# Own order of phases for each engine, and 1/sum as exp(-ln(sum)) on ScalarE in the second layer

## The chip, the cores and the metric

The kernel runs on one core of one Trainium2 chip. The metric is the device time of one execution in microseconds (us). A core has five engines with queues of their own, which meet only at semaphores: TensorE (PE, matrix products, with its weight loads listed apart as PEld), VectorE (DVE), ScalarE (ACT), GpSimd (POOL) and SyncE (SP, which here issues all DMA transfers).

## The reference

Sixteen batches of 512 tokens by 256 features pass through four graph layers. After each layer the input is added and the sum normalised: `x = layernorm(x + layer(x, adj))`.

- Layer 0: one attention head with 128 features; scores are leaky(f_i + g_j), masked by `adj`, softmaxed and applied to `h`; `h` itself is the other half of the output.
- Layer 1: eight heads of 32 features, `softmax(mask(q k^T / sqrt(32))) v`, and a projection. This is the layer that the change calls the second.
- Layer 2: messages, `deg * (x Wi + b) + adj (x Wj)`.
- Layer 3: four attention heads of 256 features of layer 0's kind with ELU, a fifth such attention over their 1024 joined features, a feed-forward pair and a layer norm with gain and offset.

## The kernel before

Tokens lie as four tiles of 128 on the partitions. All weights stay in SBUF; per batch only `x` (twice, once transposed) comes in and the result goes out, through SP. Products of layers that need full precision are sums of three products of split values (`product3`, L585).

The work of one batch is cut into 149 phases in six streams: `pre` (layer 0 up to its masked exponentials), `mid` (rest of layer 0, layers 1 and 2), `second` (scores of the second group of four heads of layer 1), `back` (layer 3 up to the exponentials), `att` (layer 3's attention, feed-forward) and `tail` (last two norms). In one step `pre` works on batch i+2, `mid` and `second` on i+1, `back` and `att` on i, `tail` on i-1 (`AHEAD`). The string `TURNS` is an order of the 149 phases written out by hand: each letter is a stream, each number how many of its next phases follow. `both` (L318) walks that one order on every engine: each engine's program holds its own part of a phase at the phase's place. An engine runs its program strictly in order, so an instruction that waits for another engine holds back whatever stands behind it.

The phases that the prediction names, with what the engines do in them:

- `h0`, `g0`, `fb0`, `ab0` (pre): product with W, spread of g and f over the partitions, masked exponentials of layer 0. `a0`: its attention; `stats0`, `norm0`: its layer norm; `x1`: transposes of the result.
- `q g`, `v`: projections of layer 1. `mx g t p`: two heads' scores for the row maxima (PE L659, DVE L1167). `mr g`: maxima turned to rows (PE L667, ACT drains them). `st g t`: four heads' transposed scores (PE L709 to L717), four exponentials (ACT L928). `pv g t`: values and row sums (PE L728, L734). `on g`: 1/sum and the product with it (DVE L1218, L1221, `weighted`). `w`: projection (PE L772). `stats1`, `norm1`, `x2` follow.
- `mj`, `mi`, `am`, `stats2`, `norm2`: layer 2 and its norm; `x3`: transposes (back).
- `wh h j`: a head's values. `g3 h`: spread of g and f; DVE takes masked row maxima (L1136, four passes). `fb h`: spread of f less the maxima. `ab h j`: sum (DVE L1154), exponential (ACT L894), mask (POOL L503). `a3 h t`: attention of one token tile (PE L641), then 1/sum, ELU (DVE L1330, ACT L984, DVE L1322 and L1325). `ht h k`: transposes (PE L579, ACT drains). `val t`: the fifth head's values (PE L837). `f`, `e`: feed-forward. `stats3`, `norm3` (which adds `beta`, prepared by GpSimd), `stats4`, `norm4`.

The eight PSUM banks are given out in the order of the phases: a fill takes the bank that has rested longest, and PE waits until that bank's last user has been moved out (`free`). The scores of one `st` take four banks, a `top` bank is held from `fb h` to `ab h 3`. SBUF buffers that are shared by streams have their own waits: `o_t` holds the group's 1/sum, then the weighted output, then layer 2's sums.

## Time and profile before

| | |
|---|---|
| median of 3 runs | 2961.26 us (2958.54 to 2962.87) |
| the profiled execution | 2961.92 us, span 2960.1 us |
| PE, DVE, ACT, POOL busy | 87%, 68%, 37%, 26% |
| mean granted TensorE clock | 0.933 |
| HBM read, written | 25.30 MB, 8.39 MB |

The span is the time from the first to the last instruction of the program. A row of the waits says which instruction waited for which, the total in us, how often, and the longest. A row of the timeline gives start and length in us, the engine, the line, what it writes and reads, shapes, and in brackets the idle time before it with what ended that. A row of the groups gives the number of instructions, busy us, mean ns of one, and the idle time ahead of them.

### The profile page before, as it was taken

How to read it: one execution, taken by the hardware profiler on the slowest of the kernel's cores; microseconds unless marked ns; L12 is line 12 of the kernel's file. 1: busy time of each engine (PE TensorE's matmuls, PEld its weight loads, DVE VectorE, ACT ScalarE, POOL GpSimd, SP SyncE). 2: the span in 40 equal slices, each digit the busy share in tenths (PEclk: the TensorE clock that was granted, in tenths of full speed). 3: DMA queues.
4: the chain of work that ended last, by engine and by line, in shares of the span. 5: the costliest groups of instructions: out<-in, count | busy, mean ns of one | idle time of the engine just before them, and what ended most of it. 6: DMA issues, size and time to landing. Idle time of an engine off the chain costs nothing. (4 is left out here: it accounts for less than half of the span.)

```text
span 2960.1 us, 48908 instructions
## 1 busy us (share of the span) xinstructions
PE 2573.2 (87%) x18308; PEld 1877.1 (63%) x18308; DVE 2020.4 (68%) x5474; ACT 1082.8 (37%) x2017; POOL 770.7 (26%) x640
## 2 busy tenths in 40 slices
PE   5789889898989989889898889989889898989976
PEld 3465757666576665757666576665757666576664
DVE  5775866848577585866849577584866849577473
ACT  1234343333434334343333524334343333524331
POOL 1021422213232231412213232231412213232231
PEclk8889999999999999999999999999999999999997
DMA  5000000000000000000000000000000000000000
GB/s 165 8 8 1 22 1 15 8 8 15 1 15 8 15 8 1 22 1 15 8 8 15 1 15 8 15 8 1 22 1 15 8 8 15 1 8 8 1 8 8
DMA packets 30632, 38.92 MB, mean 13 GB/s; under 512 B 2624, under 2 KB 24000, under 8 KB 30400
## 3 DMA queue, kind: packets, MB, share of 16 engines
q1 hardware_dynamic: 30400, 35.79, 4.0%
q8 instruction: 150, 2.46, 0.3%
q14 instruction: 82, 0.67, 0.1%
HBM read 25.30 MB, written 8.39 MB: 11 GB/s over the span
## 5 line engine op out<-in xcount | busy, mean ns | idle before, releaser
L503 POOL TENSOR_TENSOR exp_b<-exp_b,edge_t 128x512 int32<-128x512 int32 x320 | 402.7, 1277 | 1123.6 <-ACT exp_b L894 1122.7
L641 PE MATMUL bank<-vals_b,exp_b 128*128 128x257 f32 x2560 | 626.1, 392 | 41.3 <-POOL exp_b L503 26.3
L641 PEld LDWEIGHTS bank<-vals_b,exp_b 128*128 128x128 f32 x2560 | 472.0, 192 | 171.7 <-POOL exp_b L503 50.7
L894 ACT ACTIVATE exp_b<-exp_b,vals_b 128x512 f32<-128x512 f32 x320 | 224.2, 724 | 419.8 <-DVE exp_b L1154 419.8
L1167 DVE CUSTOM_DVE_ANT_0 bank<-bank,edge_bias 128x512 f32<-128x512 f32 x512 | 338.2, 721 | 10.8 <-PE bank L659 10.5
L984 ACT ACTIVATE h_sb<-bank,rden_g_b 128x256 f32<-128x256 f32 x320 | 151.5, 474 | 525.0 <-DVE rden_g_b L1330 525.0
L1136 DVE CUSTOM_DVE_ANT_0 picked<-bank,edge_bias 128x512 bf16<-128x512 f32 x384 | 241.6, 684 | 93.6 <-PE bank L611 93.4
L928 ACT ACTIVATE exp_a<-bank 128x512 f32<-128x512 f32 x512 | 263.0, 601 | 89.6 <-PE bank L717 89.6
L1322 DVE TENSOR_SCALAR h_sb<-h_sb 128x256 f32<-128x256 f32 x320 | 107.8, 337 | 219.3 <-ACT h_sb L984 219.3
L491 POOL TENSOR_TENSOR rstd_a<-var_eps_a,neg_half 128x4 f32<-128x4 f32 x48 | 50.8, 1059 | 749.4 <-DVE var_eps_a L1102 749.4
L875 ACT ACTIVATE vals_b<-bank 128x512 f32<-128x512 f32 (+2 forms) x224 | 105.9, 481 | 371.4 <-PE bank L837 282.3
L837 PE MATMUL bank<-wo_sb,ht_all 128*128 128x260 f32 x1024 | 235.3, 386 | 0.8 <-ACT ht_all L875 0.8
L1154 DVE SCALAR_TENSOR_TENSOR exp_b<-below_b,vals_b,bank 128x512 f32<-128x512 f32 x320 | 225.9, 740 | 0.8 <-PE bank L611 0.6
L837 PEld LDWEIGHTS bank<-wo_sb,ht_all 128*128 128x128 f32 x1024 | 194.8, 191 | 42.5 <-issue 13.6
L709 PE MATMUL bank<-qk 32*128 32x512 f32 x1536 | 136.0, 458 | 71.6 <-ACT exp_a L928 65.1
L1330 DVE RECIPROCAL rden_g_b<-bank 128x1 f32<-128x1 f32 x320 | 52.0, 163 | 197.6 <-PE bank L641 197.6
L1218 DVE RECIPROCAL o_t<-bank 128x512 f32<-128x512 f32 x32 | 107.4, 3358 | 84.5 <-PE bank L734 84.5
L728 PE MATMUL bank<-exp_a,vals_a 128*32 128x512 f32 x1024 | 160.8, 700 | 3.7 <-DVE max_c L1167 1.8
L1325 DVE SCALAR_TENSOR_TENSOR h_sb<-bank,rden_g_b,h_sb 128x256 f32<-128x256 f32 x320 | 154.8, 484 | 11.3
L585 PE MATMUL bank<-wh_hi,xu_hi 128*128 128x256 f32 (+1 forms) x512 | 155.9, 304 | 7.1 <-ACT vals_a L875 4.8
L659 PE MATMUL bank<-qk 32*128 32x512 f32 x512 | 125.8, 501 | 41.3 <-DVE h_sb L1325 16.4
L709 PEld LDWEIGHTS bank<-qk 32*128 32x128 f32 x1536 | 71.8, 201 | 139.9 <-issue 129.5
(174 smaller groups left out, 4851.0 us busy)
## 6 DMA issues: line engine op xcount, KB each, us to landing
x_t<-in_x_t SPq DMA_DIRECT2D x16, 512.0 KB, 3.8
xa<-in_x SPq DMA_DIRECT2D x16, 512.0 KB, 4.0
out<-h_sb SPq DMA_DIRECT2D x16, 512.0 KB, 2.9
edge_tiles<-xb SPq DMA_DIRECT2D x16, 128.0 KB, 6.0
exp_b<-in_adj SPq DMA_DIRECT2D x1, 1024.0 KB, 7.7
edge_t<-in_adj_t SPq DMA_DIRECT2D x1, 1024.0 KB, 10.0
wo_sb<-in_L_gnn_W_out SPq DMA_DIRECT2D x1, 1024.0 KB, 8.3
ht_all<-in_L_gnn_W_heads SPq DMA_DIRECT2D x8, 128.0 KB, 5.1
```

The costliest lines, as they stand in the source:

```text
L503: pool.tensor_tensor(high_exp(idx, j).bitcast(I32), high_exp(idx, j).bitcast(I32), edge_t[:, j, :], ALU.mult)\
L585: last = pe.matmul(dst, lhs[a](k), rhs[z](k), start=k == 0 and i == 0, stop=k == ks - 1 and i == 2)
L641: last = pe.matmul(bank(key)[:, i * width:(i + 1) * width], high_exp(idx, c)[:, t * P:(t + 1) * P], vals[:, c, 0:width], start=c == 0, sto ...
L709: pe.matmul(bank(("st", g, t, hh))[:], qk_of[g][k_part][at, t * P:(t + 1) * P], qk_of[g][q_part][at, :], start=i == 0, stop=False)
L728: last = pe.matmul(bank(("o", g))[at, :], vals_a[:, t, h * D1:(h + 1) * D1], exp1(g, t, hh), start=t == 0, stop=t == T - 1)
L837: last = pe.matmul(bank(key)[:, 0:F + 4], ht_all[:, c, t * P:(t + 1) * P], wo3_sb[:, c, :], start=c == 0, stop=c == H3 * KF - 1)
L894: act.activation(high_exp(idx, j), high_exp(idx, j), ACT.Exp, bias=f_and_g(idx)[2][:, j:j + 1])\
L928: act.activation(exp1(g, t, hh), bank(key)[:], ACT.Exp, scale=SCALE1).then_inc(emptied(key), 1)
L1136: dve.tensor_tensor_reduce(picked[:, t % 2, :], bank(key)[:], edge_bias[:, t, :], 1.0, START_MAX, ALU.add, ALU.max, r["g_max"][:, t:t + 1] ...
L1154: dve.scalar_tensor_tensor(high_exp(idx, j), below_row(idx), f_and_g(idx)[3][:, j:j + 1], bank(("top", idx))[:], ALU.max, ALU.add)\
L1167: dve.tensor_tensor_reduce(bank(key)[:], bank(key)[:], edge_bias[:, t, :], 1.0, START_MAX, ALU.add, ALU.max, max_c[:, g, t, hh:hh + 1]).th ...
L1325: dve.scalar_tensor_tensor(h_sb[:, t, :], bank(key)[:, 1:F + 1], row["b"]["rden_g"][:, t:t + 1], h_sb[:, t, :], ALU.mult, ALU.max).then_in ...
```

## The change

Each of the four computing engines gets an order of its own over the same 149 phases; within a stream the order of phases stays. SP walks TensorE's order, and the PSUM banks are given out in TensorE's order too. The 1/sum of layer 1 leaves VectorE: ScalarE gets a part in phase `on g`, which takes the logarithm of the row sums from PSUM into `o_t`, waits for that, and takes exp(-1 times it) in place; VectorE keeps the multiplication. ScalarE's Ln waits for the last row sum of the group and, as the buffer's earlier users stand on other engines, for the projections and layer norm of the batch before. At the start ScalarE loads the table `natural_log_exp_and_others`.

```diff
@@ -20,9 +20,20 @@
 
 AT_ONCE = {"mx": 2, "st": 4}
 STREAMS = {"p": "pre", "m": "mid", "s": "second", "b": "back", "a": "att", "t": "tail"}
-TURNS = ("b2 t m3 t b2 m b2 m b t m b t b m3 b6 m2 a3 b m2 a m2 b2 s b2 a b a m b s b a m s a s2 a2 m s2 b s b2 s a2 m b3 m3 b2 a "
-         "m a m s m b2 a b m a b m a m b m a2 m a3 m a m a m a p m2 a m2 a m a m b p m2 b2 m b2 m b p m a4 m p a m a p m a2 p2 a "
-         "p a")
+TURNS = {
+    "tensor": ("b2 t m t m b4 m p m b2 t b5 m b2 m a b m2 b a m a b a m b2 s a m b m3 b a2 m a m a m s a t s m s p "
+           "a s m s m b s m2 b m b3 s2 m b a b2 s m a2 m a m b m a m b m b m a m2 a2 b m a2 b m a m a b m2 a p "
+           "a3 m a b p m b m2 p b2 m a4 m a b p a b m a m a p m p a2"),
+    "vector": ("b2 t m t m b m b5 m t p b3 m b t b3 m2 b3 a m a m a2 m b2 a s m3 a m2 b m a m a2 s a s m s m s m s "
+           "b2 s m b m3 b3 a s b a s m2 a m a b2 m s a m b a b p b m a b3 m a m3 a4 m a3 m a m2 a p m a b6 p m "
+           "p m p m a2 m a2 m a m2 a2 p a p m a2"),
+    "scalar": ("b3 t b t b3 m p b m b m3 b4 t m b2 a b m2 b m a2 b a2 m s m2 b2 m3 s b2 a2 s m a2 m a s m2 a p m b "
+           "m4 b s m s b s2 b2 a b2 s2 b a2 m a m b m a b m b2 m t m2 b m2 b m a2 m a3 p a m2 a2 m a4 b4 m b2 "
+           "p m4 a p a m a2 p m a4 p2 m a2"),
+    "gpsimd": ("b2 t a b t m b2 m2 b3 t b4 m b3 m a b m3 b m b m a m4 a m s b t p b a s m b m b m a b m s a2 s m "
+           "a2 m s m a p m3 a b s2 m b s a b2 a m a2 m s2 b m3 b a m2 b a2 p a b a b a2 m2 b2 m a b2 a2 m a m "
+           "a m b a2 b2 a2 b m2 a b m2 b a m p a p2 m2 a m p a p a"),
+}
 
 
 AHEAD = {"pre": 2, "mid": 1, "second": 1, "back": 0, "att": 0, "tail": -1}
@@ -224,12 +235,17 @@
         phases["att"] += [("f", 0), ("f", 1), ("e", 0), ("e", 1)]
 
 
-        merged, left = [], {s: list(p) for s, p in phases.items()}
-        for turn in TURNS.split():
-            s = STREAMS[turn[0]]
-            for _ in range(int(turn[1:] or 1)):
-                merged.append((s, left[s].pop(0)))
-        assert not any(left.values()), left
+        def in_turns(turns):
+
+            merged, left = [], {s: list(p) for s, p in phases.items()}
+            for turn in turns.split():
+                s = STREAMS[turn[0]]
+                for _ in range(int(turn[1:] or 1)):
+                    merged.append((s, left[s].pop(0)))
+            assert not any(left.values()), left
+            return merged
+
+        merged = {engine: in_turns(turns) for engine, turns in TURNS.items()}
 
         fills = {("pre", "g0"): [("g", 0)], ("pre", "fb0"): [("below", 0), ("top", 0)], ("mid", "v"): ["v0", "v1"]}
         for n in (1, 2):
@@ -270,7 +286,7 @@
         for g in range(G1):
             held_until["o", g] = held_until["sum", g] = ("on", g)
         uses, place, stream_of, resting, held = [], {}, {}, list(range(8)), {}
-        for s, phase in merged:
+        for s, phase in merged["tensor"]:
             for key in fills.get((s, phase), ()):
                 uses.append(key)
                 stream_of[key], place[key] = s, resting.pop(0)
@@ -315,12 +331,12 @@
                     return [moved(old, batch)]
             return []
 
-        def both(streams, begin):
+        def both(engine, streams, begin):
             def step(i):
                 at = {s: streams[s](i + ahead) for s, ahead in AHEAD.items()
                       if s in streams and 0 <= i + ahead < B}
                 now = {s: advance(stream, s, "start") for s, stream in at.items()}
-                for s, phase in merged:
+                for s, phase in merged[engine]:
                     if s in now and now[s] == phase:
                         now[s] = advance(at[s], s, phase)
                 assert not any(now.values()), now
@@ -453,7 +469,7 @@
                 sp.wait_ge(*after(b, sig.value("norm_b", (4, T - 1))))
                 sp.dma_start(out[b].rearrange("(t p) f -> p t f", p=P), h_sb[:]).then_inc(stored, 16)
 
-            both({"pre": pre_stream, "mid": mid_stream, "tail": tail_stream}, begin)
+            both("tensor", {"pre": pre_stream, "mid": mid_stream, "tail": tail_stream}, begin)
             sp.wait_ge(stored, 16 * B)
 
         @block.gpsimd
@@ -551,7 +567,8 @@
                 yield "stats4"
                 root(b, 4)
 
-            both({"pre": pre_stream, "mid": mid_stream, "back": back_stream, "att": att_stream, "tail": tail_stream}, begin)
+            both("gpsimd", {"pre": pre_stream, "mid": mid_stream, "back": back_stream, "att": att_stream,
+                             "tail": tail_stream}, begin)
 
         @block.tensor
         def _(pe):
@@ -857,11 +874,13 @@
                                              f2_sb[:, k, :], start=k == 0, stop=k == KF - 1)
                     last.then_inc(filled(key), 1)
 
-            both({"pre": pre_stream, "mid": mid_stream, "second": second_stream, "back": back_stream,
+            both("tensor", {"pre": pre_stream, "mid": mid_stream, "second": second_stream, "back": back_stream,
                   "att": att_stream}, begin)
 
         @block.scalar
         def _(act):
+            act.preload_act_table_set("natural_log_exp_and_others")
+
             def begin(i):
                 if i == -AHEAD["mid"]:
                     act.wait_ge(loaded["mid"], 16 * n_loads["mid"])
@@ -927,6 +946,14 @@
                             act.wait_ge(*count)
                         act.activation(exp1(g, t, hh), bank(key)[:], ACT.Exp, scale=SCALE1).then_inc(emptied(key), 1)
 
+                def one_over_sums(g):
+                    for count in highest(b, product_of(("sum", g)), *[product_of(f"w{j}", -1) for j in range(2)],
+                                         sig.value("norm_2", T - 1, -1)):
+                        act.wait_ge(*count)
+                    act.activation(o_t[:, g, :], bank(("sum", g))[:], ACT.Ln).then_inc(emptied(("sum", g)), 1)
+                    act.wait_ge(*after(b, moved(("sum", g))))
+                    act.activation(o_t[:, g, :], o_t[:, g, :], ACT.Exp, scale=-1.0).then_inc(sig.raised("one_over_sums", g), 1)
+
                 yield "q", 0
                 high_qk(b, 0)
                 yield "v"
@@ -939,6 +966,8 @@
                         for p in parts["st"]:
                             yield "st", g, t, p
                             exps1(g, t, p)
+                    yield "on", g
+                    one_over_sums(g)
                 yield "x2"
                 for k in range(KF):
                     high(b, ("x", 2, k), xt_hi[:, k, :])
@@ -999,7 +1028,7 @@
                     yield "f", m
                     drain(b, f"f{m}", fs_t[:, m, :], ACT.Relu, bias=fb1_c[:, m:m + 1])
 
-            both({"pre": pre_stream, "mid": mid_stream, "second": second_stream, "back": back_stream,
+            both("scalar", {"pre": pre_stream, "mid": mid_stream, "second": second_stream, "back": back_stream,
                   "att": att_stream}, begin)
 
         @block.vector
@@ -1214,9 +1243,7 @@
                     low(b, ("x", 1, k), xt_lo[:, k, :], xt_hi[:, k, :])
 
                 def weighted(g):
-                    dve.wait_ge(*after(b, product_of(("sum", g))))
-                    dve.reciprocal(o_t[:, g, :], bank(("sum", g))[:]).then_inc(emptied(("sum", g)), 1)
-                    for count in highest(b, moved(("sum", g)), product_of(("o", g))):
+                    for count in highest(b, sig.value("one_over_sums", g), product_of(("o", g))):
                         dve.wait_ge(*count)
                     dve.tensor_tensor(o_t[:, g, :], bank(("o", g))[:], o_t[:, g, :], ALU.mult).then_inc(emptied(("o", g)), 1)
 
@@ -1370,7 +1397,7 @@
                 yield "norm4"
                 norm(b, 4, "b", h_sb, h_sb, "norm_b", lambda t: (4, t))
 
-            both({"pre": pre_stream, "mid": mid_stream, "second": second_stream, "back": back_stream,
+            both("vector", {"pre": pre_stream, "mid": mid_stream, "second": second_stream, "back": back_stream,
                   "att": att_stream, "tail": tail_stream}, begin)
     return sig.seen
 
```

## Rows read from the trace of the kernel before

**Rows 1.** The page: busy time, share, count; granted clock in 40 slices.

```profile
PE 2573.2 (87%) x18308; PEld 1877.1 (63%) x18308; DVE 2020.4 (68%) x5474; ACT 1082.8 (37%) x2017; POOL 770.7 (26%) x640
...
PEclk8889999999999999999999999999999999999997
```

**Rows 2.** Line L772: count, ns min/median/max, first and last start.

```profile
L772 PE MATMUL bank<-wo_sb,o_t x256: 378/380/632, 127.1 to 2781.7; 128*128 128x256 f32 x128
```

**Rows 3.** One period: length, busy PE, PEld, DVE, ACT, POOL, clock, DMA, GB/s.

```profile
1177.40:1355.20 177.80, 157.16 (x1139) 114.78 (x1138) 124.23 (x336) 67.16 (x125) 48.05 (x39) 0.94 0.03 10
```

**Rows 4.** PE's waits over the span: total us, times, longest.

```profile
PE bank L579 <- DVE xa L1107: 72.6, 46, 4.0
PE bank L709 <- ACT exp_a L928: 65.1, 36, 3.9
PE bank L641 <- POOL exp_b L503: 26.3, 49, 3.0
...
PE bank L659 <- DVE h_sb L1325: 16.4, 30, 0.9
...
PE bank L846 <- ACT ht_all L875: 13.3, 16, 0.8
...
PE bank L659 <- DVE qk L1089: 11.3, 16, 2.4
```

**Rows 5.** Timeline of DVE around one reciprocal of group 0.

```profile
1316.54 3.36 DVE L1218 RECIPROCAL o_t<-bank 128x512 f32<-128x512 f32 x1 [0.36 <-PE bank L734]
...
1320.54 0.74 DVE L1154 SCALAR_TENSOR_TENSOR exp_b<-below_b,vals_b,bank 128x512 f32<-128x512 f32 x1
...
1323.96 0.74 DVE L1154 SCALAR_TENSOR_TENSOR exp_b<-below_b,vals_b,bank 128x512 f32<-128x512 f32 x1
```

**Rows 6.** Timeline of ACT in the same stretch.

```profile
1324.73 0.72 ACT L894 ACTIVATE exp_b<-exp_b,vals_b 128x512 f32<-128x512 f32 x1 [2.34 <-DVE exp_b L1154]
1325.36 2.04 ACT L928 ACTIVATE exp_a<-bank 128x512 f32<-128x512 f32 x4
```

**Rows 7.** Timeline of PE in the same stretch.

```profile
1320.68 2.00 PE L641 MATMUL bank<-vals_b,exp_b 128*128 128x257 f32 x8
1326.57 1.65 PE L709 MATMUL bank<-qk 32*128 32x512 f32 x12 [3.89 <-ACT exp_a L928]
...
1333.27 0.97 PE L709 MATMUL bank<-qk 32*128 32x512 f32 x12
```

**Rows 8.** Groups of instructions over the span, shapes kept apart.

```profile
L503 POOL TENSOR_TENSOR exp_b<-exp_b,edge_t 128x512 int32<-128x512 int32 x320 | 402.7, 1277 | 1123.6 <-ACT exp_b L894 1122.7
L1167 DVE CUSTOM_DVE_ANT_0 bank<-bank,edge_bias 128x512 f32<-128x512 f32 x512 | 338.2, 721 | 10.8 <-PE bank L659 10.5
L928 ACT ACTIVATE exp_a<-bank 128x512 f32<-128x512 f32 x512 | 263.0, 601 | 89.6 <-PE bank L717 89.6
...
L894 ACT ACTIVATE exp_b<-exp_b,vals_b 128x512 f32<-128x512 f32 x320 | 224.2, 724 | 419.8 <-DVE exp_b L1154 419.8
...
L875 ACT ACT_TABLE_LOAD x1 | 1.3, 1283 | 0.7 <-PEq L1400 0.7
```

**Rows 9.** Timelines of DVE (three rows) and POOL (one).

```profile
1234.96 3.27 DVE L1107 TENSOR_SCALAR xa<-xa,mv_a,rstd_a 128x256 f32<-128x256 f32 x4
...
1240.89 0.68 DVE L1136 CUSTOM_DVE_ANT_0 picked<-bank,edge_bias 128x512 bf16<-128x512 f32 x1
...
1365.52 1.38 DVE L1107 TENSOR_SCALAR xa<-xa,mv_a,rstd_a 128x256 f32<-128x256 f32 x4 [1.12 <-POOL rstd_a L491]
...
1235.12 2.64 POOL L498 TENSOR_TENSOR xbb<-xb,beta_bc 128x512 f32<-128x512 f32 x2 [1.99 <-DVE h_sb L1363]
```

**Rows 10.** The chain that ended last: start, us, line; two phases of 12 products.

```profile
2792.50 3.12 PE bank L585 x24
```

## The prediction

> **What bounds the kernel now.** I read the page first: TensorE (PE) is busy 87% of the span, VectorE (DVE) 68%, and PE's granted clock is below full in nearly every slice [rows 1]. So PE is the engine to count on, in its stalls as much as in its work. The projection `w` comes once a batch; its first and last matmuls are 2654.6 us apart [rows 2], 15 periods of 177.0 us. In one such window PE is busy 157.2 of 177.8 us [rows 3]: over 20 us of each period PE does nothing. The list of PE's waits says where [rows 4], divided by 16 batches: 4.5 us where `x1` waits for VectorE's first layer norm, 4.1 us where a tile of scores (L709) waits for ScalarE's exponentials, 1.6 us for GpSimd's masks of the third layer (L503), 1.0 and 0.7 us where `mx` waits for VectorE, 0.8 us ahead of `f0`. Every other wait is under 1.1 us a batch. What the change is worth is what becomes of these.
>
> The profiled execution took 2961.9 us (span 2960.1), against a median of 2961.3 us: I work from 2961.9.
>
> **Part 1, the reciprocal.** The 4.1 us have one origin, seen in three timelines. On VectorE the reciprocal of 128x512 starts at 1316.54 and lasts 3.36 us; behind it in program order stand the sums of head 3, `ab 3 0` at 1320.54 and `ab 3 1` at 1323.96 [rows 5]. ScalarE's queue has the exponential of `ab 3 1` ahead of the four of the score tile `st 1 0`, so these start at 1325.36 only [rows 6], though PE had left that tile for an `a3` tile at 1320.68 [rows 7]. PE's next score tile needs two of those banks, and PE idles 3.89 us until 1326.57; its first 12 matmuls then take 1.65 us, where the same 12 take 0.97 us at 1333.27. The clock was at its lower level, and that reaches over the rest of the tile, a transpose and the next `pv`: I put it at 2.1 us (0.7 read, the rest in proportion).
>
> After the change VectorE keeps only the multiplication there, `st 1 0` stands ahead of `ab 3 *` in ScalarE's order, and the other order of fills leaves one bank of `st 1 0` to wait for, with an `a3` tile (2.0 us [rows 7]) on PE in between. Taken: -6.0 us a batch; bounds -6.0 and, if only the idle time goes, -3.9. VectorE is relieved of 2 x 3.36 us a batch. The second reciprocal of each batch stands over `val 0` of PE, and L772 is not among PE's long waits: worth 0.
>
> What is added: two activations of 128x512 a group. Ln reads PSUM; nearest is the exponential from PSUM at 0.60 us, from SBUF 0.72 [rows 8]. With the hand-over between them, taken 1.5 us a pair, bounds 1.2 to 1.8. ScalarE is busy about 37%, so the work hides; its place in the queue is part 4.
>
> **Part 2, the start of a step.** `x1` waits because `norm0` comes late on VectorE and slowly: four `tensor_scalar` of 128x256 take 3.27 us at 1234.96, against 1.38 for the same four at 1365.52 [rows 9]. GpSimd's 2.64 us `beta` addition starts at 1235.12, beside the slow ones. The Trainium skill, "SBUF — State Buffer", section "Who interferes with whom", gives the reason: a `tensor_scalar` in a two-port mode and a GpSimd instruction want one pair of ports, and the second blocks for the whole of the first. The trace agrees with 3.27 beside 1.38; by the rule any of the new order's `tensor_scalar`s that meets a mask can lose 1.28 us, a cost of unknown sign.
>
> In the new VectorE order `norm0` comes behind head 0's `wh` and `g3`: the mask pass of four times 0.68 us (some 3 us with its small steps) is now ahead of it. GpSimd's `beta` addition then ends beside `a0` and `stats0`, and `norm0` should run in 1.4. PE gets `h0`, `fb 0`, both `wh 1` and `g3 1` ahead of `q 0`. VectorE does much the same work in this stretch either way and PE is behind it, so the stall moves from `x1` to the spreads of `g3 0` and `fb 0` and shrinks by the faster norm: -1.9 us. Bounds: -4.5 (it all goes) and +3.0 (the mask pass delays `x1` with nothing beside it).
>
> **Part 3, maxima and feed-forward.** `mx 1 0` had ht, two `wh 2` (1.56 us each [rows 10]) and `mr 0` between it and `q 1`; now fourteen phases with three `a3` tiles. The waits for `qk` and for `h_sb` should go, -1.7 us [rows 4]. Against it `mr 0` follows the last maxima with one `a3` tile between: two maxima of 0.72 us [rows 8] and a copy less that tile, +0.8 with the queue; net -0.9 (bounds -1.7 and 0). `f0` now has `am 1` ahead of it: -0.8 (bounds -0.8, 0).
>
> **Part 4, what the new order adds.** ScalarE's program has Ln of group 0 ahead of all four exponentials of head 2 (`ab 2 0` to `ab 2 3`), although PE comes to that last row sum after `fb 2`. So these exponentials, ready on VectorE's side earlier, stand behind an instruction that waits for PE; behind them wait GpSimd's masks, and behind those `a3 2 0`. From the last sum on: 1.5 (pair), 0.7 (first exponential), four masks of 1.28 us [rows 8] and 0.2 for the hand-overs, 7.5 us. PE has a transpose, two `wh 3` and `mr 1` (4 us by rows 10) and three quarters of `a3 2 0` (1.4): 2.1 us idle. In group 1 `ab 3 3` alone is behind: 1.5 + 0.7 + 1.28 + 0.3 against a transpose (0.4) and 1.4: 2.0. The lower clock cost 2.1 us after an idle of 3.89; after half of that I take 0.6 each. Together +5.3 us; bounds 0 (those sums are late anyway) and +11.1 (no part of `a3` beside it, 3.5 and 3.4 idle, 2.1 of clock each). Two smaller ones: `val 0` follows `ht 3 1` with 0.2 us of work between, and `x2` no longer stands between `val 3` and `g3 4`: together +1.4, bounds 0 and +2.5.
>
> On GpSimd the `fb2` addition and two masks now stand ahead of `stats2`'s root, so `norm2` starts later; PE has `f 1`, `e 0` and `e 1` ahead of `x3`, and I count 0. SP follows TensorE's order: the load behind `h0 1`, the store behind `norm4` and the load behind `mi 1` move, each with tens of phases until its user: 0.
>
> **Sum.** -6.0 - 1.9 - 0.9 - 0.8 + 5.3 + 1.4 = -2.9 us a batch. The stretches before and after the 15 periods hold one more batch in pieces, so 16 times: -46 us, 2916 us. All bounds at their best: -13.0 a batch, -208 us; at their worst +12.7, +203.
>
> **The rivals.** *The new waits don't come* (chance 0.25): the exponentials of heads 2 and 3 are late by VectorE in any case, part 4 with its two smaller ones costs 0 and the rest stays: -9.6 a batch, 2808 us. For it: GpSimd's L503 already waits long for ScalarE, and PE's present waits for L503 are short. Against: by my reading VectorE has the four sums some 5 us before ScalarE may take them.
>
> *ScalarE's queue takes the place of the reciprocal* (0.19, slower): Ln waits for PE's last sum, and `a3 2 0` and `a3 3 0` idle 3.5 and 3.4 us with 2.1 us each for the lower clock, +11.1 in place of +5.3. It decides from 8.2 us a batch on; here it makes +2.9 a batch, 3008 us. For it: the order as written. Against: PE could have 2 us more work beside each than I count.
>
> *The step's start eats it* (0.08, within 0.2%): the mask pass ahead of `norm0` makes part 2 cost 1.0 instead of giving 1.9: 2962 us.
>
> *Tables reload* (0.04, slower): if Ln and Exp sat in different tables, two loads a pair of 1.28 us [rows 8], four a batch, all in front of the masks: +5.1, net +2.2, 2997 us. The trace has one load in the whole execution; the diff loads one table for both at the start. The Trainium skill, "ScalarE: Activation LUTs", section "Table sets: the hidden batching unit", lists a set with exp and ln; its own price, 2.66 us a switch, would make it +10.6 a batch, 3085 us.
>
> **Chances.** My forecast, a gain of 0.5 to 6 us a batch, has 0.44 (2865 to 2955 us); with the larger gain faster has 0.69, same 0.08, slower 0.23. This kernel's runs are 0.15% apart, so 0.2% is what can be told from no change. The range reaches into both sides: 2815 to 2985 us, leaving out the best third of the large gain and the worse half of the slower cases.
>
> **What would show it.** No 3.36 us reciprocals; PE's wait of L709 for L928 from 65 to under 10 us; `x1`'s wait for L1107 lower, with waits of L611 for VectorE in its place; PE waits of L641 for L503 up from 26 towards 80 us, at `a3 2 0` and `a3 3 0`; one table load. The prediction is wrong if the period stays above 177 us, or if L641's waits do not grow, when part 4 is wrong and the time lies near 2810.

## The result, and the profile after

The changed kernel takes 2833.2 us (median of 4 runs, 2830.5 to 2836.6) against 2960.5 us before in the same series: a ratio of 0.957 (95% interval 0.9554 to 0.9587), 127 us less. The forecast was 2916 us in a range of 2815 to 2985 us: the sign was right, the time lies in the range, and the gain is nearly three times the one forecast. The profiled execution has a span of 2834.8 us.

The page of the changed kernel, answering [rows 1]:

```profile
PE 2489.7 (88%) x18308; PEld 1857.1 (66%) x18308; DVE 1915.9 (68%) x5442; ACT 1102.4 (39%) x2081; POOL 767.6 (27%) x640
...
PEclk8789999999999999999999999999999999999988
```

VectorE has 32 instructions less, ScalarE 64 more: two a group in place of one reciprocal. PE issues the same 18308 matmuls and is busy 83.5 us less, so part of the gain lies inside its busy time. The mean granted clock rose from 0.933 to 0.947. With two levels, 1.2 and 2.4 GHz, that is a share of 13.4% of the span at the lower one before and 10.6% now, 397 and 300 us; twice the speed in those 97 us is worth up to 48 us. That is over the whole span; the steps between its start and its end are read apart below.

The first product of `w` (L789 now) and one period, answering [rows 2, 3]:

```profile
L789 PE MATMUL bank<-wo_sb,o_t x256: 377/379/635, 124.8 to 2642.4; 128*128 128x256 f32 x128
```

```profile
1282.80:1452.13 169.33, 153.59 (x1145) 115.12 (x1144) 117.63 (x334) 68.63 (x130) 47.79 (x39) 0.96 0.04 10
```

The two starts are 2517.6 us apart, 15 periods of 167.8 us, against 177.0 before. PE is idle 15.7 us of the period shown, against 20.6.

PE's waits, answering [rows 4] (L628 is the spread of `g3` and `fb`, L658 `a3`, L676 `mx`, L596 the transposes, L726 `st`):

```profile
PE bank L628 <- DVE top_f L1173: 87.6, 38, 3.5
PE bank L628 <- DVE g_r L1141: 69.7, 32, 4.2
PE bank L658 <- POOL exp_b L519: 57.9, 93, 3.0
...
PE bank L596 <- DVE xa L1136: 3.5, 1, 3.5
PE bank L676 <- DVE qk L1118: 3.3, 16, 0.9
...
PE bank L726 <- ACT exp_a L947: 1.7, 2, 0.9
```

Three large waits of before are gone: the score tile's 65.1 us are 1.7, `x1`'s 72.6 are 3.5, `qk`'s 11.3 are 3.3. In their place PE waits for VectorE at the spreads, twice as long as it did for `x1`, and longer for the masks, 57.9 us in 93 waits against 26.3 in 49.

Where the masks are late can be read around `a3 3 0`. VectorE's sums of head 3, then ScalarE, GpSimd and PE:

```profile
1268.49 2.72 DVE L1183 SCALAR_TENSOR_TENSOR exp_b<-below_b,vals_b,bank 128x512 f32<-128x512 f32 x4
```

```profile
1275.53 0.60 ACT L953 ACTIVATE o_t<-bank 128x512 f32<-128x512 f32 x1 [1.47 <-PE bank L751]
1276.16 0.63 ACT L955 ACTIVATE o_t<-o_t 128x512 f32<-128x512 f32 x1
1276.70 0.70 ACT L913 ACTIVATE exp_b<-exp_b,vals_b 128x512 f32<-128x512 f32 x1
```

```profile
1277.48 1.26 POOL L519 TENSOR_TENSOR exp_b<-exp_b,edge_t 128x512 int32<-128x512 int32 x1 [2.06 <-ACT exp_b L913]
```

```profile
1275.89 1.47 PE L658 MATMUL bank<-vals_b,exp_b 128*128 128x257 f32 x6
1278.80 2.44 PE L658 MATMUL bank<-vals_b,exp_b 128*128 128x257 f32 x10 [1.44 <-POOL exp_b L519]
```

The fourth sum is ready by 1271.2; its exponential starts at 1276.70, 5.5 us later, because Ln stands ahead of it and waits for PE's last row sum (L751). The mask follows, and PE idles 1.44 us inside `a3 3 0`. At `a3 2 0` the same makes three shorter gaps, 0.29, 0.52 and 0.52 us.

The groups of the new instructions, and the one table load (busy us, mean ns):

```profile
L955 ACT ACTIVATE o_t<-o_t 128x512 f32<-128x512 f32 x32 | 20.2, 630 | 1.0
L953 ACT ACTIVATE o_t<-bank 128x512 f32<-128x512 f32 x32 | 19.1, 597 | 62.0 <-PE bank L751 62.0
L882 ACT ACT_TABLE_LOAD x1 | 1.3, 1283 | 0.7 <-PEq L1427 0.7
```

A pair takes 1.26 us in the rows above, from the start of Ln to the end of Exp, and ScalarE stands still 62 us over the span in front of Ln, 1.9 us a time. That is the price to look at, not the 39 us of work.

### Where the gain came from

Each matmul belongs to a phase by its place in PE's program. For every phase I took the time from its first matmul to that of the next phase, with idle stretches over 0.15 us set apart, as a mean over the twelve steps from 2 to 13. Change a batch, in us:

| term of the forecast | forecast | measured | of it idle |
|---|---|---|---|
| part 1: `st`, `pv` of group 1 | -6.0 | -6.2 | -3.9 |
| part 2: start of a step, up to `mx 0` and `a3 0`, without `pre` | -1.9 | +1.7 | +1.3 |
| part 3: `q 1`, `mx 1`, `mr`, all `ht`, head 2's `wh`/`g3`/`fb`, `st`/`pv` of group 0, `a3 1` | -0.9 | -7.9 | -3.3 |
| `f 0` | -0.8 | -0.9 | -0.8 |
| part 4: `a3 2`, `a3 3` | +5.3 | +3.3 | +2.8 |
| `val 0`, `g3 4` | +1.4 | +1.15 | +1.2 |
| the rest | 0 | +0.5 | -0.3 |
| sum | -2.9 | -8.35 | -3.15 |

15 times -8.35 are the 125 us by which the two spans differ.

Of the 8.35 us, 5.2 are time in which PE is busy. The trace's record of the granted clock shows where most of it comes from. Over the same twelve steps PE was busy at the lower level for 18.0 us a batch before and for 9.5 now: 4.4 and 0 in part 1's phases, 8.1 and 0 in part 3's, 5.5 and 9.5 at the start of a step. Twice the speed in 8.5 us gives back 4.25 of the 5.2. One step, before from `q 1` to the first `pv`, after from `q 1` to the step's end (length, busy PE, PEld, DVE, ACT, POOL, clock, DMA, GB/s):

```profile
1266.47:1302.67 36.20, 31.44 (x248) 22.15 (x249) 28.83 (x80) 16.26 (x31) 7.51 (x6) 0.91 0.00 1
```

```profile
1209.31:1346.00 136.69, 127.72 (x1000) 92.86 (x998) 89.28 (x254) 57.35 (x110) 34.52 (x29) 1.00 0.03 9
```

### The profile page after: what moved, and what is told of

Same layout as the page of the kernel before. It is cut to its first block, busy times and chain, and to the rows that moved or that the text cites. A ratio compares the mean times of both kernels' runs of the same rounds, so it can differ in the third digit from the quotient of the medians.

```text
span 2834.8 us, 49081 instructions
## 1 busy us (share of the span) xinstructions
PE 2489.7 (88%) x18308; PEld 1857.1 (66%) x18308; DVE 1915.9 (68%) x5442; ACT 1102.4 (39%) x2081; POOL 767.6 (27%) x640
## 4 chain that ended last, share of the span: by engine, by line
PE 58%; DVE 19%; POOL 9%; issue 7%; ACT 3%; DVEq 0%; POOLq 0%
PE bank L658 17%; PE bank L854 8%; PE bank L602 6%; POOL exp_b L519 6%; PE bank L745 4%; PE bank L751 4%; PE bank L726 3%; PE bank L676 3%; PE bank L628 2%; PE bank L596 2%; DVE h_sb L1136 2%; DVE picked L1165 2%; PE bank L789 2%; DVE exp_b L1183 2%; DVE xb L1136 2%
## 5 line engine op out<-in xcount | busy, mean ns | idle before, releaser
L658 PE MATMUL bank<-vals_b,exp_b 128*128 128x257 f32 x2560 | 633.9, 392 | 57.9 <-POOL exp_b L519 57.9
L658 PEld LDWEIGHTS bank<-vals_b,exp_b 128*128 128x128 f32 x2560 | 469.1, 192 | 187.1 <-POOL exp_b L519 95.1
L947 ACT ACTIVATE exp_a<-bank 128x512 f32<-128x512 f32 x512 | 264.3, 603 | 180.2 <-PE bank L734 180.2
L1349 DVE TENSOR_SCALAR h_sb<-h_sb 128x256 f32<-128x256 f32 x320 | 100.0, 313 | 173.0 <-ACT h_sb L1013 173.0
L602 PE MATMUL bank<-wh_hi,xu_hi 128*128 128x256 f32 (+1 forms) x512 | 165.5, 323 | 4.3 <-DVE xu_lo L1116 2.0
L1352 DVE SCALAR_TENSOR_TENSOR h_sb<-bank,rden_g_b,h_sb 128x256 f32<-128x256 f32 x320 | 154.9, 484 | 11.3
L602 PE MATMUL bank<-wh_lo,xu_hi 128*128 128x256 f32 (+1 forms) x512 | 155.4, 304 | 0.0
L602 PE MATMUL bank<-wh_hi,xu_lo 128*128 128x256 f32 (+1 forms) x512 | 155.1, 303 | 0.0
L745 PE MATMUL bank<-exp_a,vals_a 128*32 128x512 f32 x1024 | 137.8, 608 | 0.0
L726 PE MATMUL bank<-qk 32*128 32x512 f32 x1536 | 132.3, 428 | 4.0 <-ACT exp_a L947 1.7
L751 PE MATMUL bank<-exp_a,vals 128*32 128x512 f32 x1024 | 134.0, 593 | 0.0
L676 PE MATMUL bank<-qk 32*128 32x512 f32 x512 | 126.4, 501 | 8.3 <-DVE qk L1118 3.3
```

What stands on the lines that cost most here:

```text
L602: last = pe.matmul(dst, lhs[a](k), rhs[z](k), start=k == 0 and i == 0, stop=k == ks - 1 and i == 2)
L658: last = pe.matmul(bank(key)[:, i * width:(i + 1) * width], high_exp(idx, c)[:, t * P:(t + 1) * P], vals[:, c, 0:width], start=c == 0, sto ...
L726: pe.matmul(bank(("st", g, t, hh))[:], qk_of[g][k_part][at, t * P:(t + 1) * P], qk_of[g][q_part][at, :], start=i == 0, stop=False)
L745: last = pe.matmul(bank(("o", g))[at, :], vals_a[:, t, h * D1:(h + 1) * D1], exp1(g, t, hh), start=t == 0, stop=t == T - 1)
L751: last = pe.matmul(bank(("sum", g))[at, :], vals_0[:, 0, 0:1].to_broadcast([P, D1]), exp1(g, t, hh), start=t == 0, stop=t == T - 1)
L947: act.activation(exp1(g, t, hh), bank(key)[:], ACT.Exp, scale=SCALE1).then_inc(emptied(key), 1)
```

## The experiments

The line numbers of a row are those of its kernel. Letters in the diffs are streams as in `TURNS`; "..." is what stays.

### Orders or Ln: e1, e2, e14

e1 keeps Ln and Exp and gives all four engines the one order of before; e2 keeps the new orders and gives VectorE its reciprocal back.

```diff
e1:
-    "tensor": (...), "vector": (...), "scalar": (...), "gpsimd": (...)
+    all four: the string of the kernel before
e2, ScalarE:
-                    yield "on", g
-                    one_over_sums(g)
e2, VectorE in weighted(g):
+                    dve.wait_ge(*after(b, product_of(("sum", g))))
+                    dve.reciprocal(o_t[:, g, :], bank(("sum", g))[:]).then_inc(emptied(("sum", g)), 1)
```

> The one order of before on all engines, with Ln and Exp on ScalarE in place of the reciprocal. Theory A (the reciprocal's 3.36 us on VectorE made the wait of score tile st 1 1, and nothing else of the gain): st 1 1's wait of 3.9 us and the clock behind it go, 6 us a batch, 2865 us; the waits for VectorE at x1 (72 us), g3 2 and mx stay. Rival B (in one order the pair Ln, Exp takes 1.5 us and the product 0.7 in the same chain, against 3.4 and 0.7): the wait only shrinks by about 1.9 us, with some clock 3 us a batch, 2913 us. Rival C (the orders do all): within 10 us of 2960.

> The four new orders, with VectorE's reciprocal as before and nothing on ScalarE in phase on. Theory A (parts add up): it loses the 6 us a batch that the reciprocal cost, about 2930 us, with a wait of some 4 us back at a score tile of group 1. Rival D (the new orders alone hide the reciprocal: VectorE has it where TensorE is busy with wh 3, mr 1 and a3, and ScalarE no longer waits for the last sum ahead of the exponentials of heads 2 and 3): no wait at the score tiles, the waits of a3 2 0 and a3 3 0 (1.3 and 1.4 us a batch) go, 2785 us or a little above.

e1: 3008.2 us, ratio 1.0147 (1.0127 to 1.0167): slower than before, and outside what each theory expected. e2: 2780.5 us, ratio 0.9387 (0.9373 to 0.9401): rival D's case, a little under its 2785 us. The orders alone give 182 us, and the swap to Ln, where the change puts it, takes 53 back.

Why e1 loses, in ScalarE's timeline and, in the last row, VectorE's:

```profile
1342.86 0.72 ACT L905 ACTIVATE exp_b<-exp_b,vals_b 128x512 f32<-128x512 f32 x1 [2.34 <-DVE exp_b L1175]
1343.48 2.04 ACT L939 ACTIVATE exp_a<-bank 128x512 f32<-128x512 f32 x4
...
1371.49 0.39 ACT L886 ACTIVATE vals_b<-bank 128x260 f32<-128x260 f32 x1 [4.96 <-PE bank L846]
1372.39 0.39 ACT L886 ACTIVATE vals<-bank 128x264 f32<-128x264 f32 x1 [0.51 <-PE bank L690]
1372.68 0.59 ACT L945 ACTIVATE o_t<-bank 128x512 f32<-128x512 f32 x1
```

```profile
1338.05 0.69 DVE L1240 TENSOR_TENSOR o_t<-bank,o_t 128x512 f32<-128x512 f32 x1 [2.70 <-ACT o_t L947]
```

First: with no reciprocal left on VectorE, its product now idles 2.70 us for Exp (L947) with the sums of head 3 behind it. ScalarE still waits 2.34 us for the sum of `ab 3 1` ahead of the score tile's exponentials, and PE's wait for them is 52.7 us, against 65.1 before. Second: in the one order the second `on` stands behind the drains of `val 0` and `h0 0`, so Ln waits until PE has done these, and with it VectorE's product and PE's `w 0`, which now idles 39.1 us in 16 waits. Its granted clock is 0.921, and `val`, `w` and `a3 1` take 2.4 us a batch more without counting the idle time.

e14 moves only that Ln.

```diff
 "scalar" of e1
-... a m a m a p m2 a m2 ...
+... a m a m2 a p m a m2 ...
```

> e1_one_order_ln (3008.2 us) with one change: in ScalarE's order the second group's Ln and Exp stand ahead of the drains of val 0 and h0 0, not behind them. Theory A (e1 lost because Ln stood behind a drain that waits for PE's val 0, so that VectorE's product and then w 0 were late): PE's 39 us of waits of w 0 for o_t go, with the lower clock behind them: 2940 to 2960 us. Rival B (Ln itself costs the time in one order; w 0 still waits, for another engine): 2990 to 3010 us. Rival C (half): 2961 to 2989 us.

2940.3 us, ratio 0.9936 (0.992 to 0.9953): theory A, at its lower edge. `w`'s idle 2.45 us and 1.8 us of longer `w` and `val` are gone. So Ln in the one order was never dear; its place was.

### The score tile: e5

```diff
 "scalar", the other engines in the one order, reciprocal on VectorE
-... m s m b2 a b m a b m a m ...
+... m s m b a m b a m b2 a m ...
```

> The order of before on all four engines and the reciprocal on VectorE; one change: in ScalarE's order the exponentials of head 3's sums (ab 3 0, ab 3 1, ab 3 2) stand behind those of the score tiles st 1 0 and st 1 1. Theory A (ScalarE's place in the queue makes PE's 65 us of waits for L928, not the reciprocal by itself): that wait falls below 10 us, 3.9 us of idle time and 1 to 2 us of lower clock a batch go, 16 times: 2865 to 2885 us. Rival B (VectorE's reciprocal makes it, through the row sums of a3 2 2 that ScalarE's queue also has ahead of st 1 0): the wait stays over 40 us, 2950 to 2965 us. Rival C (the sums held back make a3 3 0 late): the wait falls, and PE waits 1 to 3 us a batch for GpSimd's masks of head 3 in its place: 2910 to 2945 us.

2903.2 us, ratio 0.9811 (0.9796 to 0.9826), with PE's waits:

```profile
PE bank L588 <- DVE h_sb L1336: 28.8, 20, 1.8
...
PE bank L718 <- ACT exp_a L939: 12.2, 33, 1.3
```

Theory A holds for the wait, nearly: with both reciprocals still on VectorE it falls from 65.1 to 12.2 us (under 10 were expected), and group 1 of `st`/`pv` takes 5.6 us a batch less. The time is 18 us above A's bound, as 1.5 us of idle time a batch appears at `ht 2 0`, the transposes of head 2 (L588 for `h_sb`), and `g3 2` and `a3 1 0` take 1.0 us longer: a part of the gain was given back in other phases.

### Ln behind the exponentials: e3

```diff
 "scalar"
-... m4 b s m s b s2 b2 a b2 s2 b ... m2 b m2 b m a2 ...
+... m4 b s2 b s2 b2 a b m b s2 b ... m2 b m b m2 a2 ...
```

`on 0` goes behind `ab 2 3`, `on 1` behind `ab 3 3`; nothing else.

> The kernel after, with ScalarE's phase on 0 moved behind ab 2 3 and on 1 behind ab 3 3. If ScalarE's wait for the last row sum holds back the exponentials behind it, as part 4 has it, the waits of L658 for GpSimd's masks at a3 2 0 and a3 3 0 (1.3 and 1.4 us, with clock 3.3 us a batch) go and nothing comes back: 3.3 times 16 off, about 2780 us. Rival: those masks are late by VectorE's sums or by GpSimd's own pace in any case; the waits stay, 2833 us.

2773.6 us, ratio 0.9366 (0.9352 to 0.938): part 4's case, a little under the 2780 us expected. PE's waits for the masks fall from 57.9 us to

```profile
PE bank L656 <- POOL exp_b L517: 17.3, 35, 3.0
```

and the table by phases differs from the changed kernel in little but `a3 2` and `a3 3`: 2.75 us a batch less idle, 1.07 less besides. The clock has no part in the 1.07, as it was at its full level in these phases of the changed kernel too (the row of 1.00 above). It goes with the four gaps a batch that are gone: in the trace's single records of `a3 2 0` matmuls start 0.22 us apart and overlap by 0.16 us, and the first one behind a gap lasts 0.48 us where the others take 0.38. So a gap costs 0.27 us beyond its idle time, and four of them the 1.07. With Ln in this place the swap costs nothing against e2 (ratios 0.9366 and 0.9387).

### Part 3: e6, e7, e9, e10, e11

e6 and e7 try the forecast's reading of part 3, the distance of `q 1` from `mx 1`: e6 lengthens it in the one order, e7 shortens it in e3.

```diff
e6, every engine, reciprocal on VectorE
-... m2 a3 b m2 a m2 b2 s b2 a b ...
+... m2 a3 b s m2 a m2 b4 a b ...
e7, "tensor" of e3 ("vector" and "scalar" likewise)
-... a m b2 s a m b m3 b a2 m a m a m ...
+... a m b2 a m b m3 b a2 m a m s a m ...
```

> The order of before on all four engines and the reciprocal on VectorE; one change, the same on every engine: the projections q 1 stand behind fb 1, ahead of eight phases (two maxima, a3 0 3, two more maxima, ab 1 0 and ab 1 1 among them). Theory A (part 3's gain is q 1 drawn away from mx 1, and the lower clock that goes with the wait): PE's wait of 2.35 us for qk ahead of mx 1 0 goes, with 1.5 to 2.5 us of lower clock in q 1, ht and mx: 16 times 4 to 5, 2880 to 2900 us. Rival B (the wait alone): 2922 to 2937 us. Rival C (VectorE is behind in this whole stretch, and two subtractions sooner make fb 1's and mx 0's users late by as much): 2950 to 2975 us.

> The changed kernel with Ln and Exp moved behind head 2's and head 3's exponentials (e3_ln_behind, 2773.6 us); one change: q 1 stands behind mr 0 on PE and behind a3 1 1 on VectorE and ScalarE, two phases ahead of mx 1 0 (as close as before). Theory A (the distance of q 1 from mx 1 is what part 3 gained): PE waits 1.5 to 2.5 us a batch for qk again, with 1 to 2 us of lower clock: 2815 to 2845 us. Rival B (the wait without a lower clock): 2797 to 2814 us. Rival C (VectorE is no longer behind at this place): under 0.5 us of wait, 2768 to 2782 us.

e6: 2941.5 us, ratio 0.9939 (0.9924 to 0.9954), above A's case and B's: `q 1` and `mx` gain 3.4 us a batch, and 1.6 of idle time at `ht 0 0`, 0.6 at `mr` and 0.4 at `a3 1` take most of it back. e7: 2785.6 us, ratio 0.9415 (0.9401 to 0.9429), just over C's bound: no long wait for `qk`, 1.1 us a batch at `ht 0 0` instead. The distance of that one pair is not the cause by itself.

e9, e10 and e11 take e3 and sort VectorE's, ScalarE's and both engines' phases from `v` to `mr 1` into PE's order of that stretch; PE's order stays the new one.

```diff
-    phases v ... mr 1 in the engine's own order
+    the same phases, sorted by their place in "tensor"
```

> e3_ln_behind (2773.6 us) with VectorE's phases from v to mr 1 (head 0's and head 1's attention, all maxima, the first group's scores) sorted into PE's order of that stretch; the other three engines as they were. Theory A (part 3's gain of some 7.9 us a batch comes from VectorE's own order): PE waits 2 to 4 us a batch for VectorE again, with 1 to 3 us of lower clock: 2820 to 2890 us. Rival B (PE's new order carries it, VectorE's differs without effect): 2768 to 2785 us. Rival C (a part of it): 2786 to 2819 us.

> e3_ln_behind (2773.6 us) with ScalarE's phases from v to mr 1 sorted into PE's order of that stretch; the other three engines as they were. Theory A (ScalarE's own order carries the gain, as it did for the score tile in e5_scores_first): PE waits 2 to 4 us a batch behind ScalarE's queue, with 1 to 3 us of lower clock: 2820 to 2890 us. Rival B (no effect): 2768 to 2785 us. Rival C (a part of it): 2786 to 2819 us.

> e3_ln_behind (2773.6 us) with both VectorE's and ScalarE's phases from v to mr 1 in PE's order. Theory A (own orders carry part 3's gain): the two losses add or more, 2850 to 2900 us, with the lower-clock time back near 400 us. Rival B (PE's order carries it): 2768 to 2790 us. Rival C (one engine held behind the other costs once): as the dearer of the two single runs.

e9: 2844.4 us, ratio 0.9612 (0.9598 to 0.9626): A. e10: 2807.4 us, ratio 0.9483 (0.9469 to 0.9498): C. e11: 2891.3 us, ratio 0.9768 (0.9753 to 0.9783): A. Against e3 the losses are 71, 34 and 118 us, so the two add, and a little more. 118 us are 7.4 us a batch, about as much as part 3's 7.9, but they do not all lie in part 3's phases. By phases these take 4.7 us a batch more in e11 than in e3, at `ht 0`, `mr 0` and in slower matmuls of `wh 2` and `a3 1`; the other 3.0 are at `v` and `mx 0`. `q 1`, `mx 1` and the first group's `st` and `pv` keep their gain in e11. So of part 3's 7.9 us, VectorE's and ScalarE's own orders carry 4.7; the other 3.1 stay with PE's new order and what else is new, and no run takes these apart. PE's waits in e11:

```profile
PE bank L592 <- DVE h_sb L1348: 28.6, 20, 3.0
PE bank L672 <- DVE qk L1114: 25.2, 26, 1.6
PE bank L680 <- DVE max_cols L1199: 24.1, 17, 4.9
```

In e3 these are 5.8, 3.3 and 9.5 us. The same stretch of one step, from `v` to `wh 3`, e3 and then e11 (length, busy PE, PEld, DVE, ACT, POOL, granted clock):

```profile
1177.49:1229.62 52.13, 51.37 (x415) 34.78 (x413) 40.29 (x114) 25.40 (x48) 9.97 (x8) 0.97 0.04 12
```

```profile
1215.86:1274.10 58.24, 53.58 (x415) 36.29 (x413) 41.85 (x113) 23.28 (x44) 8.80 (x7) 0.95 0.03 10
```

PE has 415 instructions in both. Idle time grows from 0.8 to 4.7 us and busy time by 2.2. Over the span the granted clock is 0.951 in e3 and 0.933 in e11: 272 and 387 us at the lower level.

### The start of a step: e4, e8, e12, e13, e15, e16

In the changed kernel VectorE has no gap from `x3` to `fb 1`, and PE waits for it there. Six runs move the last norms of the batch before within or out of that stretch.

```diff
e4, "vector" of the changed kernel: norm3 behind g3 0
-... b2 t m t m b m b5 m t ...
+... b2 t m2 b m b4 t b m t ...
e8, "vector" of e3: norm4 behind q 0
-... p b3 m b t b3 m2 b3 a ...
+... p b3 m b4 m t m b3 a ...
```

> The kernel after, with VectorE's norm3 (3.3 us of the batch before) moved behind the mask pass of g3 0, so that rounding, mask pass and norm0 come 3.3 us earlier. Theory (VectorE's whole work between x3 and the mask pass of g3 1 is what TensorE waits for at the start of a step): the waits of L628 at g3 0 and fb 0 (3.6 and 1.8 us a batch) fall by some 3 us, the one at fb 1 (3.0) grows by as much or x1 gets one: within 0.7 us a batch of after, 2822 to 2844 us. Rival (only the order of that work was wrong): 3.2 us a batch off, 2782 us.

> e3_ln_behind (2773.6 us) with one change: in VectorE's order norm4 (4.60 us for four instructions beside GpSimd's masks) stands behind q 0 instead of ahead of wh 1 and g3 1. Theory A (PE's wait of 3.0 us at fb 1 is made by what stands ahead of head 1's mask pass on VectorE): that wait goes, norm4 runs in 1.4 to 3 us in its new place, and 0.5 to 1 us of lower clock goes too: 16 times 3 to 4, 2708 to 2727 us. Rival B (as with norm3 in e4_norm3_later, another engine's order holds something behind norm4: the output's store, then a3 0's exponentials into the same tile): the wait moves to a3 0 or mx 0, 2765 to 2800 us. Rival C (half of it): 2740 to 2760 us.

e4: 2886.2 us, ratio 0.9743 (0.9727 to 0.9759), slower than the changed kernel by 53 us and outside both cases: the wait for `g_r` falls from 69.7 to 22.9 us, and one of 68.2 us for `x1` comes up. e8: 2765.0 us, ratio 0.934 (0.9324 to 0.9356), rival B's case at its lower edge: `norm4` takes 1.37 us in its new place instead of 4.60, and the stretch gives 3.2 us a batch, but `mx 0`, whose bank waits for `a3 0`'s ELU, takes 1.9 back, and `a3 0`, `wh 2` and `x1` another 0.8.

e12 repeats e4's move in e8 and was to take GpSimd's beta addition out of the way:

```diff
e12: "vector" as in e4 (on e8), and "gpsimd"
-... t a b t m b2 m2 b3 t ...
+... t a b m b2 m2 t b3 t ...
```

> e8_norm4_later (2765.0 us) with norm3 behind g3 0 on VectorE (as in e4_norm3_later, which lost 53 us) and, on GpSimd, the beta addition that waits for norm3 moved behind the root of stats0. Theory A (e4 lost because GpSimd's queue held that root behind the beta addition): PE's wait for g_r at g3 0 falls by 2 to 3 us a batch, x1 waits under 1 us, and the gain of 1 to 3 us a batch stays: 2715 to 2750 us. Rival B (VectorE is never idle there, so the wait only moves, to x1 or q 0): 2755 to 2775 us. Rival C (norm3 itself delays norm0 and x1 as in e4): x1 waits 3 to 5 us, 2800 to 2825 us.

2812.6 us, ratio 0.9499 (0.9483 to 0.9515), 47 us above e8 and in rival C's case. The phase moved on GpSimd, `norm3`, holds no work of that engine, so the addition stayed where it was. VectorE and GpSimd:

```profile
1177.00 1.38 DVE L1130 TENSOR_SCALAR xa<-xa,mv_a,rstd_a 128x256 f32<-128x256 f32 x4 [3.57 <-POOL rstd_a L501]
```

```profile
1173.51 2.48 POOL L508 TENSOR_TENSOR xbb<-xb,beta_bc 128x512 f32<-128x512 f32 x2 [10.36 <-DVE h_sb L1384]
1175.95 1.02 POOL L501 TENSOR_TENSOR rstd_a<-var_eps_a,neg_half 128x4 f32<-128x4 f32 x1
```

The addition (L508) waits for `norm3`; the root of `stats0` (L501) stands behind it, and VectorE's `norm0` idles 3.57 us for that root. A move on VectorE was undone by the order of GpSimd. e13 puts the addition behind the root, e15 in addition `norm0` ahead of `norm3`:

```diff
e13, "gpsimd" of e8, "vector" as in e12
-... b2 t a b t m b2 m2 b3 t b4 ...
+... b2 t a t m3 b6 t b4 ...
e15, "gpsimd" as in e13, "vector" of e8
-... b2 t m t m b m b5 m t p b3 ...
+... b2 t m2 b m b5 m t2 p b3 ...
```

> e8_norm4_later (2765.0 us) with norm3 behind g3 0 on VectorE, and on GpSimd the phases wh 0 0 to wh 0 2, under which the beta addition stands, behind stats0. In e12_norm3_both the phase moved on GpSimd was norm3, which holds no work of that engine, so the beta addition stayed ahead of the root and the run repeated e4's move alone. Theory A (GpSimd's queue holds the root of stats0 behind the beta addition, which waits for norm3): norm0 no longer idles 3.6 us for the root, x1's wait falls from 3.9 us to 1 us or less, g3 0's wait stays low: 2735 to 2760 us. Rival B (VectorE's three more microseconds ahead of norm0 make x1 late by themselves): x1 waits 2 to 4 us, 2785 to 2812 us. Rival C (the wait moves on to q 0 and fb 1, which need VectorE as well): x1 under 1 us, 2761 to 2784 us.

> e13_beta_behind_root (2794.9 us) with norm3 one phase later on VectorE: behind norm0, not ahead of it. GpSimd's beta addition waits for norm3, so it no longer runs beside norm0. Theory A (norm0's 3.27 us in e13, against 1.38 in e8, are the addition beside it, and x1's wait is that and norm3's place): norm0 takes 1.4 us, x1's wait of 2.1 us goes with its lower clock, g3 0's wait stays low: 2735 to 2760 us. Rival B (norm0 is slow in this place whatever runs beside it): norm0 over 2.5 us, x1 waits over 1 us, 2775 to 2800 us. Rival C (norm0 is quick, and what VectorE then does late makes q 0 and fb 1 wait as much as x1 did): 2761 to 2785 us.

e13: 2794.9 us, ratio 0.9447 (0.9433 to 0.9461). The idle time ahead of `norm0` is gone, `x1` waits 2.1 us a batch in place of 3.8. But now the addition runs beside `norm0` as it did before the change [rows 9]:

```profile
1167.51 3.27 DVE L1130 TENSOR_SCALAR xa<-xa,mv_a,rstd_a 128x256 f32<-128x256 f32 x4
```

```profile
1167.67 2.64 POOL L508 TENSOR_TENSOR xbb<-xb,beta_bc 128x512 f32<-128x512 f32 x2 [6.59 <-DVE h_sb L1384]
```

That is rival B's case, and the neighbour makes part of it. e15: 2770.2 us, ratio 0.9352 (0.9336 to 0.9367). `norm0` takes 1.38 us, as A said, `x1` does not wait, and the time is rival C's, because `q 0` now waits for `x1`'s subtraction (PE's longest row there):

```profile
PE bank L596 <- DVE xt_lo L1110: 55.1, 16, 4.0
```

e16 takes `norm3`, `stats4` and `norm4` out of the stretch, behind `q 0`, with the beta addition and the root of `stats4` moved behind the bo addition on GpSimd.

```diff
e16, "vector" of e8 ("gpsimd" with its beta addition under wh 1 0)
-... b2 t m t m b m b5 m t p b3 m b4 m t m b3 ...
+... b2 t m2 b m b5 m p b3 m b4 m t3 m b3 ...
```

> e8_norm4_later (2765.0 us) with the whole tail of the batch before, norm3, stats4 and norm4, behind q 0 on VectorE, and GpSimd's beta addition and the root of stats4 behind its bo addition (wh 1 0), so that no mask waits for them. Theory A (in e8, e12, e13 and e15 VectorE was busy without a break from x3 to fb 1, so a wait there only moves until work leaves that stretch; some 5 us of norm3 and stats4 leave it here): PE's waits for g_r, xt_lo, xa and top_f fall by 3 to 4 us a batch and the later store costs a3 0 up to 2: 2700 to 2740 us. Rival B (a3 0's exponentials into the tile that is stored, and with them the maxima behind them on VectorE, are late by as much): PE waits 3 us a batch or more in mx 0 for h_sb, 2750 to 2800 us. Rival C (the tail slowed beside GpSimd's masks makes all maxima late): over 2800 us.

2828.9 us, ratio 0.9562 (0.9546 to 0.9578): A's first half and, dearer than it was put, rival B. The time lies where rival C put it, but C's reason is not seen: `norm4`'s instructions take 0.41 us each here, as they did before the change. The stretch gives 4.3 us a batch, and `mx 0` and `a3 0` take 8.5:

```profile
PE bank L670 <- DVE h_sb L1346: 108.6, 14, 7.8
```

`a3 0`'s exponentials are written into the tile that the late `norm4` has to have stored first, and a bank of `mx 0` waits behind them. That VectorE's work bounds the stretch fits e12 to e15, which only move one wait from `x1` to `q 0`. Taking the tail out of it cost more than it gave in the one place tried, as `h_sb` is one buffer; a second buffer for it wasn't tried.

The best version is e8, 6.6% under before and 68 us under the changed kernel.

## Why the prediction was wrong

That the time lies in the range is in part luck, as errors cancelled: against the forecast part 3 came out 7.0 us a batch better and part 4 2.0, part 2 3.6 worse. Without part 2's miss the time would be some 2776 us (2833 less 16 times 3.6), below the range.

**The step that failed is part 3.** It was put at -0.9 us a batch and measured -7.9, which is more than the whole error of -5.4. Two things are missing in its working. It took PE's idle time from two rows, `qk` and `h_sb`, and left out the waits at head 2's `g3` (1.4 us a batch, in the two rows below) and the first group's `st` (0.4).

```profile
PE bank L611 <- ACT ht_all L875: 12.6, 15, 0.8
...
PE bank L611 <- DVE exp_b L1154: 9.3, 15, 0.6
```

And it put nothing for the lower clock: of the 7.9 us, 4.5 are phases that take less time while PE is not idle (`q 1` 4.13 to 2.86 us, `ht` 6.04 to 4.65), and about 4.0 of these are the 8.1 us at the lower level that are gone. Part 1 counted that cost behind a wait; part 3 had waits of the same kind and did not. The cause that the prediction gave, the fourteen phases now between `q 1` and `mx 1`, is not enough: in e6 the waits moved to other phases, and in e7 the pair stood close again at a cost of only 12 us. Instead, e9 to e11 show that 4.7 of the 7.9 us hang on VectorE's and ScalarE's own orders in that stretch; what carries the other 3.1 stays open. The bound of -1.7 was no bound: it was the sum of the rows that were looked at.

**Part 1: the size was right, its origin not.** -6.0 was forecast, -6.2 measured: 3.9 of idle time as taken, and 2.3 of slower matmuls where 2.1 was taken for the lower clock (4.4 us at that level are gone). But "the reciprocal" was named as the one origin. e5 keeps the reciprocals and gets 5.6 of it by ScalarE's order alone; e1 drops them and gets 2.0. e2 keeps them in the new orders, and PE's wait for the score tiles' exponentials is 2.0 us over the span. The prediction did say that `st 1 0` stands ahead of `ab 3 *` in the new order; that clause carried the step.

**Part 2 had the wrong sign:** -1.9 forecast, +1.7 measured. `norm0` did run in 1.4 us and `x1`'s wait did go (72.6 to 3.5 us). What failed is the assumption that the rest shrinks by the norm's gain: PE now reaches `g3 0` and `fb 1` while VectorE has `norm3`, the mask pass and `norm4` ahead of them, and `norm4` became dear. PE was also at the lower level for 4.0 us a batch more in this part. `norm4`'s instructions, before and then after (count, ns of the shortest, the median and the longest):

```profile
L1107 DVE TENSOR_SCALAR h_sb<-h_sb,mv_b,rstd_b x64: 403/408/414, 361.3 to 2956.4; 128x256 f32<-128x256 f32 x64
```

```profile
L1136 DVE TENSOR_SCALAR h_sb<-h_sb,mv_b,rstd_b x64: 408/1362/1386, 345.7 to 2831.1; 128x256 f32<-128x256 f32 x64
```

In the new order they run beside GpSimd's masks. The Trainium skill, "SBUF — State Buffer", section "Who interferes with whom", has the rule that was weighed there, that such an instruction, in a two-port mode, and one of GpSimd lock each other out of a shared pair of ports. The runs agree: the four instructions of `norm0` take 3.27 us beside the addition in e13 and 1.38 in e15. The prediction put its cost down as of unknown sign and then counted the one case that gains, `norm0`'s 1.9 us; `norm4` lost 3.2 us beside the masks (four in 4.6 us instead of 1.4).

**`f 0`** gave 0.9 us (0.8 forecast).

**Part 4's mechanism is shown**, by the rows above and by e3, which removes it and only it. Its size was 3.3 in place of 5.3: idle 1.31 and 1.44 us instead of 2.1 and 2.0. At `a3 2 0` the way from the last row sum to the last mask took 7.0 us against 7.5 (the sum ends at 1246.95, the four masks at 1253.95), and PE used each mask as it came. The 0.6 us of lower clock that was put behind each wait did not come, as the granted clock stayed at 1.00; about as much was lost in the four gaps instead (1.07 us, e3). The two smaller items came to 1.15 against 1.4. So Ln costs ScalarE no time worth counting, and its place 3.8 us a batch (e3).

**The rivals.** "The new waits don't come" would have been 2808 us, nearer than the forecast, for a wrong reason: the waits came (57.9 us), and part 3 paid for them. "ScalarE's queue takes the place" did not decide here; it did in e1. Tables were loaded once. Of the signs named, the reciprocals, the score tile's wait, `x1`'s wait and the waits at the spreads came out as written, the masks' row went from 26 to 58 and not 80, and the period fell below 177 us.

**What stays open.** Of the 5.2 us a batch by which PE is busy less, the clock explains 4.25. The rest may be the price of gaps, as in `a3 2 0`: gaps over 0.15 us are 17.75 a batch now against 24.25. No run separates that from shorter gaps or from matmuls that wait for their weight load. The 48 us of the whole span are less than 15 times 4.25, as PE is at the lower level longer than before at the start and the end of the run.

## What to carry to other kernels

With one order for all engines, every instruction that waits for another engine holds back independent work of its own engine; an order of its own for each engine was worth 182 us here, with the reciprocal left where it was (e2). Before an instruction is moved to an idle engine, look at what stands behind it in that engine's queue: Ln and Exp cost 53 us in front of the masked exponentials and nothing behind them. When idle time is counted, count the slower matmuls behind it too, and every wait of the stretch, not the longest two. And a loss as large as a gain need not be the same gain taken back: e11 lost what part 3 had won, but more than a third of it in other phases.

## What the runs showed of the hardware

Short instructions on VectorE can become many times longer beside GpSimd. In e8 three steps on 128x4 elements run beside GpSimd's last mask and its bo addition:

```profile
1166.78 0.63 DVE L1164 TENSOR_TENSOR z_max_b<-g_max_b,vals_b 128x4 f32<-128x4 f32 x1
1167.44 1.19 DVE L1166 SCALAR_TENSOR_TENSOR m_max_b<-z_max_b 128x4 f32<-128x4 f32 x1
1168.67 1.19 DVE L1169 TENSOR_TENSOR top_f<-vals_b,m_max_b 128x4 bf16<-128x4 f32 x1
```

```profile
1167.35 2.49 POOL L510 TENSOR_TENSOR xa<-xa,bo_bc 128x512 f32<-128x512 f32 x2
```

The same three take 0.17, 0.16 and 0.16 us in the changed kernel at 1182.69, where GpSimd is idle. Each of the last two lasts about as long as one half of the addition (1.25 us). The page of the Trainium skill named above says that an instruction of VectorE with two inputs in SBUF contends with one of GpSimd that reads SBUF; these rows agree. The mask passes of 128x512 just before, with one input in PSUM, keep their 0.69 us.

Ln from PSUM takes 0.60 us and Exp in SBUF 0.63, the pair with its hand-over 1.26, against 3.36 us of the reciprocal of the same tile [rows 5].
